# A state-space scan on one core: four of sixteen part products weighed by PE and ACT, six drives on GpSimd

### What is the reference?

```python
dt = jax.nn.softplus(jnp.einsum('blr,er->ble', dt_in, dt_proj_w) + dt_proj_b)
A = -jnp.exp(A_log)
def step(h, inp):
    dt_t, B_t, C_t, u_t = inp
    dA = jnp.exp(dt_t[..., None] * A)
    h = dA * h + (dt_t * u_t)[..., None] * B_t[:, None, :]
    y = jnp.einsum('bds,bs->bd', h, C_t)
    return (h, y)
_, ys = jax.lax.scan(step, h0, (T(dt), T(Bm), T(Cm), T(u)))
y = jnp.swapaxes(ys, 0, 1) + D_param * u
y = y * _silu(z)
return jnp.einsum('ble,de->bld', y, out_proj_w)
```

### What does the change do?

States 0, 4, 8 and 12 are no longer weighed by POOL. For them PE turns the state by transpositions (columns of 124 steps in four blocks, two blocks at a time into one new PSUM bank), ACT copies the turned blocks to SBUF with the scale C, which is then one number for each partition (two copies of 124x256 for each half of a state), and PE multiplies the turned blocks by the identity into y, which turns them back and adds them. C itself is loaded, turned by PE and copied by ACT once for each pair. POOL makes six drives (0, 4, 7, 8, 12, 15) in place of three; DVE makes ten. The states have 8 buffers in place of 4, the drives of POOL three in place of two. The gate becomes one instruction for both halves. On PE the direct term comes third, the output product of the pair before comes after part 3, and ACT keeps the output after state 9 in place of state 6.

The diff, without its empty lines:

```diff
--- before.py
+++ after.py
@@ -781,11 +781,15 @@
     DEPTH = 4
     RING = 8
-    POOL_DRIVES = (5, 10, 15)
+    TURNED = (0, 4, 8, 12)
+    POOL_DRIVES = (0, 4, 7, 8, 12, 15)
     LEAD = 4
+    SPARE = 3
     EARLY = 3
+    BLOCKS = ROWS
+    WEIGHED = [n for n in range(STATES) if n not in TURNED]
     DVE_DRIVES = [n for n in range(STATES) if n not in POOL_DRIVES]
-    NDVE, NPOOL = len(DVE_DRIVES), len(POOL_DRIVES)
+    NDVE, NPOOL, NTURN, NWEIGH = len(DVE_DRIVES), len(POOL_DRIVES), len(TURNED), len(WEIGHED)
     LAST = DVE_DRIVES[-1]
     with Scope(nc, "scan") as sc:
         slots, halves = range(SLOTS), range(KH)
@@ -798,16 +802,20 @@
         bc = [sc.sb(f"bc{r}", [P, 2, PAIR]) for r in range(RING)]
         drive = [sc.sb(f"drive{r}", [P, KH, PAIR]) for r in range(DEPTH)]
-        pdrive = [sc.sb(f"pdrive{r}", [P, KH, PAIR]) for r in range(2)]
-        state = [sc.sb(f"state{r}", [P, KH, PAIR]) for r in range(DEPTH)]
+        pdrive = [sc.sb(f"pdrive{r}", [P, KH, PAIR]) for r in range(SPARE)]
+        state = [sc.sb(f"state{r}", [P, KH, PAIR]) for r in range(RING)]
+        c_rows = [sc.sb(f"c_rows{s}", [STATES, 2, PAIR]) for s in slots]
+        c_cols = [sc.sb(f"c_cols{s}", [P, BLOCKS, STATES]) for s in slots]
+        rows = [sc.sb(f"rows{r}", [P, BLOCKS, DI]) for r in range(2)]
         part = [sc.sb(f"part{r}", [P, KH, PAIR]) for r in range(DEPTH)]
-        gated = [sc.sb(f"gated{k}", [P, PAIR]) for k in halves]
+        gated = sc.sb("gated", [P, KH, PAIR])
         out_sb = [sc.sb(f"out_sb{s}", [P, ROWS * D]) for s in slots]
         dtu_ps = sc.ctx.enter_context(nc.psum_tensor("scan.dtu_ps", [P, KH, 512], F32))
         decay_ps = [sc.bank(f"decay_ps{k}") for k in halves]
         decay = [bank[:, 0:PAIR].rearrange("p (b t) -> p b t", b=2) for bank in decay_ps]
-        y_ps = [sc.bank(f"y_ps{k}") for k in halves]
+        y_ps = sc.ctx.enter_context(nc.psum_tensor("scan.y_ps", [P, KH, 512], F32))
         out_ps = sc.bank("out_ps")
+        turn_ps = sc.bank("turn_ps")
         weights_in, a_ready, zeroed = (sc.sem(n) for n in ("weights_in", "a_ready", "zeroed"))
         primed, diag_ready = sc.sem("primed"), sc.sem("diag_ready")
@@ -818,6 +826,23 @@
                                 "summed"))
         gated_ready, out_done, out_kept = (sc.sem(n) for n in ("gated_ready", "out_done", "out_kept"))
         out_sent = [sc.sem(f"out_sent{s}") for s in slots]
+        c_in = [sc.sem(f"c_in{s}") for s in slots]
+        seen, c_turned, c_ready, turned, rows_ready, returned = (
+            sc.sem(n) for n in ("seen", "c_turned", "c_ready", "turned", "rows_ready", "returned"))
+        def columns(j):
+            return slice(j * HALF, (j + 1) * HALF)
+        def wait_free(eng, t, s, n):
+            if n < RING and is_job(t, s, 0):
+                return
+            where, before = ((t, s), n - RING) if n >= RING else (job_before(t, s), n + RING)
+            if before in TURNED:
+                eng.wait_ge(turned, (number(*where) * NTURN + TURNED.index(before) + 1) * 2)
+            else:
+                eng.wait_ge(parted, number(*where) * NWEIGH + WEIGHED.index(before) + 1)
         LAPS = STATES // RING
@@ -837,6 +862,9 @@
                     sp.dma_start(ins[s][:, :, :, :].rearrange("p x k c -> p (x k c)"),
                                  spill[bass.ds(number(t, s), 1)].rearrange("a p x k c -> (a p) (x k c)")
                                  ).then_inc(ins_in[s], 16)
+                    sp.dma_start(c_rows[s][:, :, :].rearrange("n x c -> n (x c)"),
+                                 rates[bass.ds(number(t, s), 1)].rearrange("a n x c -> (a n) (x c)")
+                                 ).then_inc(c_in[s], 16)
                 def load_rates(t, s, n):
@@ -846,7 +874,10 @@
                 def refill(t, s, n):
-                    sp.wait_ge(parted, number(t, s) * STATES + n + 1)
+                    if n in TURNED:
+                        sp.wait_ge(scanned, (number(t, s) * STATES + n + 1) * KH + KH)
+                    else:
+                        sp.wait_ge(parted, number(t, s) * NWEIGH + WEIGHED.index(n) + 1)
                     if n + RING < STATES:
                         load_rates(t, s, n + RING)
                     elif not is_job(t, s, PAIRS - 1):
@@ -862,7 +893,7 @@
                         refill(t, s, n)
                     if not is_job(t, s, 0):
-                        sp.wait_ge(gated_ready, number(t, s) * KH)
+                        sp.wait_ge(gated_ready, number(t, s))
                         if not is_job(t, s, PAIRS - 1):
                             load(*job_after(t, s))
                         store(*job_before(t, s))
@@ -883,13 +914,56 @@
                 pe.wait_ge(weights_in, 48)
                 pe.wait_ge(diag_ready, 3)
-                def add_up(t, s, n):
-                    pe.wait_ge(parted, number(t, s) * STATES + n + 1)
+                def add_up(t, s, n, first=False):
+                    pe.wait_ge(parted, number(t, s) * NWEIGH + WEIGHED.index(n) + 1)
                     for k in halves:
-                        last = pe.matmul(y_ps[k][:, 0:PAIR], ident[:, :], part[n % DEPTH][:, k, :], start=False,
-                                         stop=(n == STATES - 1))
+                        last = pe.matmul(y_ps[:, k, 0:PAIR], ident[:, :], part[WEIGHED.index(n) % DEPTH][:, k, :],
+                                         start=first, stop=(n == STATES - 1))
                     last.then_inc(summed, 1)
+                def add_direct(t, s):
+                    for k in halves:
+                        pe.matmul(y_ps[:, k, 0:PAIR], d_diag[k][:, :], ins[s][:, U, k, :], start=False, stop=False)
+                def turn_c(t, s):
+                    pe.wait_ge(c_in[s], t * 16 + 16)
+                    if not is_job(t, s, 0):
+                        pe.wait_ge(rows_ready, number(t, s) * NTURN * 2 - 2)
+                    pe.sem_inc(seen, 1)
+                    for j in range(BLOCKS):
+                        last = pe.transpose(turn_ps[0:HALF, j * STATES:(j + 1) * STATES], c_rows[s][:, 1, columns(j)],
+                                            ident[0:STATES, 0:STATES])
+                    last.then_inc(c_turned, 1)
+                def turn_state(t, s, n, half):
+                    at = number(t, s) * NTURN + TURNED.index(n)
+                    pe.wait_ge(scanned, (number(t, s) * STATES + n + 1) * KH + KH)
+                    if half == 1 or n != TURNED[0] or not is_job(t, s, 0):
+                        pe.wait_ge(rows_ready, at * 2 + half)
+                    if n == TURNED[0] and half == 0:
+                        pe.wait_ge(c_ready, number(t, s) + 1)
+                    if n == TURNED[-1] and half == 0 and not is_job(t, s, PAIRS - 1):
+                        pe.wait_ge(c_ready, number(t, s) + 2)
+                    for j in range(2):
+                        for k in halves:
+                            last = pe.transpose(turn_ps[0:HALF, j * DI + k * P:j * DI + (k + 1) * P],
+                                                state[n % RING][:, k, columns(2 * half + j)], ident[:, :])
+                    last.then_inc(turned, 1)
+                def turn_back(t, s, n):
+                    at = number(t, s) * NTURN + TURNED.index(n)
+                    pe.wait_ge(rows_ready, at * 2 + 2)
+                    for k in halves:
+                        for j in range(BLOCKS):
+                            last = pe.matmul(y_ps[:, k, columns(j)], rows[TURNED.index(n) % 2][0:HALF, j, k * P:(k + 1) * P],
+                                             ident[0:HALF, 0:HALF], start=False, stop=False, skip_group_check=True)
+                    last.then_inc(returned, 1)
                 def project(t, s):
@@ -899,24 +973,41 @@
                             for k in halves:
                                 at = b * L + half * HALF
                                 last = pe.matmul(out_ps[0:HALF, (2 * half + b) * D:(2 * half + b + 1) * D],
-                                                 gated[k][:, at:at + HALF], half_out[:, k, :], start=(k == 0),
+                                                 gated[:, k, at:at + HALF], half_out[:, k, :], start=(k == 0),
                                                  stop=(k == KH - 1))
                     last.then_inc(out_done, 1)
                 def pair(t, s):
+                    if is_job(t, s, 0):
+                        turn_state(t, s, TURNED[0], 0)
+                    turn_state(t, s, TURNED[0], 1)
                     if not is_job(t, s, 0):
-                        pe.wait_ge(gated_ready, number(t, s) * KH)
+                        pe.wait_ge(gated_ready, number(t, s))
                     pe.wait_ge(ins_in[s], t * 16 + 16)
-                    for k in halves:
-                        pe.matmul(y_ps[k][:, 0:PAIR], d_diag[k][:, :], ins[s][:, U, k, :], start=True, stop=False)
+                    add_up(t, s, 1, first=True)
+                    turn_state(t, s, TURNED[1], 0)
```

(92 more changed lines are left out.)

### What did one profiled run look like?

The page is one execution under the profiler, slowest core; times in us unless marked ns, Lnnn a source line. Parts: engine busy times, 40 slices in busy tenths (PEclk is TensorE's granted clock), DMA queues, the critical chain, the costliest instruction groups (busy, mean ns, idle before and its releaser), DMA issues. The chain is left out here.

```text
span 4337.5 us, 64117 instructions
## 1 busy us (share of the span) xinstructions
PE 3379.6 (78%) x17158; PEld 2067.1 (48%) x17158; DVE 3258.9 (75%) x4545; ACT 1803.6 (42%) x3223; POOL 2379.3 (55%) x1525
## 2 busy tenths in 40 slices
PE   7767875677777677777675866998798984999999
PEld 3433332233233233222233755777576773666666
DVE  5659997999999999999995775555454437555555
ACT  1217674444444444444442333554222333444443
POOL 5526666888998989989985751222221003222222
PEclk9878887988998999999997767999899995999999
DMA  1213335555655555556552220000000112322222
GB/s 56 59 53 127 146 132 190 191 194 189 211 191 192 196 194 198 202 190 198 190 194 64 82 65 20 22 22 21 20 16 14 36 35 61 68 67 64 62 61 51
DMA packets 201502, 471.09 MB, mean 109 GB/s; under 512 B 54760, under 2 KB 117336, under 8 KB 193240
## 3 DMA queue, kind: packets, MB, share of 16 engines
q1 hardware_dynamic: 201432, 470.23, 33.8%
HBM read 390.40 MB, written 79.74 MB: 108 GB/s over the span
## 5 line engine op out<-in xcount | busy, mean ns | idle before, releaser
L1056 POOL TENSOR_TENSOR scan.part<-scan.state,scan.bc 128x992 f32<-128x992 f32 x512 | 1158.6, 2288 | 166.2 <-DVE scan.state L1004 88.9
L890 PE MATMUL scan.y_ps<-scan.part,keep.ident 128*128 128x496 f32 x2048 | 970.6, 611 | 268.0 <-POOL scan.part L1056 267.8
L943 ACT ACTIVATE scan.decay_ps<-scan.ins,scan.a_neg 128x494 f32<-128x494 f32 x1024 | 689.9, 676 | 870.0 <-DVE scan.state L1004 870.0
L1004 DVE TENSOR_TENSOR_SCAN scan.state<-scan.decay_ps,scan.drive 128x496 f32<-128x496 f32 x832 | 929.7, 1166 | 0.0
L890 PEld LDWEIGHTS scan.y_ps<-scan.part,keep.ident 128*128 128x128 f32 x2048 | 373.6, 196 | 842.8 <-POOL scan.part L1056 525.2
L987 DVE TENSOR_TENSOR scan.drive<-scan.dtu_ps,scan.bc 128x992 f32<-128x992 f32 x416 | 483.6, 1163 | 7.1 <-ACT scan.dtu_ps L935 7.1
L2492 POOL TENSOR_TENSOR moe2.accT<-moe2.accT,moe2.wy 128x256 f32<-128x256 f32 x217 | 160.5, 740 | 526.0 <-DVE moe2.wy L2453 526.0
L2443 DVE TENSOR_SCALAR moe2.hid<-moe2.hid_ps,moe2.b 128x512 f32<-128x512 f32 x248 | 186.2, 751 | 201.8 <-PE moe2.hid_ps L1617 199.9
L2410 ACT ACTIVATE moe2.hid<-moe2.hid_ps,moe2.b 128x512 f32<-128x512 f32 x248 | 170.4, 687 | 365.5 <-PE moe2.hid_ps L1617 365.5
L1617 PE MATMUL moe2.hid_ps<-moe2.x_top,moe2.w_high 128*128 128x256 bf16 x992 | 273.5, 276 | 18.8 <-DVE moe2.x_low L1581 18.8
L913 PE MATMUL scan.y_ps<-scan.ins,scan.d_diag 128*128 128x496 f32 x128 | 114.5, 1049 | 212.2 <-DVE scan.gated L1011 189.0
(11 more groups left out here) (309 smaller groups left out, 6592.8 us busy)
## 6 DMA issues: line engine op xcount, KB each, us to landing
scan.bc<-rates SPq DMA_DIRECT2D x512, 496.0 KB, 4.3
scan.ins<-spill SPq DMA_DIRECT2D x32, 1488.0 KB, 7.9
spill<-min.kept SPq DMA_DIRECT2D x32, 992.0 KB, 3.8
moe2.gates<-spread SPq DMA_DIRECT2D x62, 512.0 KB, 6.2
spill<-min.steps SPq DMA_DIRECT2D x32, 496.0 KB
tok.xt<-xT SPq DMA_DIRECT2D x16, 512.0 KB, 8.5
tokens<-tok.h SPq DMA_DIRECT2D x16, 248.0 KB
tokens<-tok.xn SPq DMA_DIRECT2D x16, 248.0 KB
```

The source lines that it names most:

```text
L890: last = pe.matmul(y_ps[k][:, 0:PAIR], ident[:, :], part[n % DEPTH][:, k, :], start=False, stop=(n == STATES - 1))
L943: act.activation(decay[k][:, :, 1:L], dt[:, :, 1:L], ACT.Exp, scale=a_neg[:, k, n:n + 1]).then_inc(decay_ready, 1)
L1004: dve.tensor_tensor_scan(state[n % DEPTH][:, k, :], decay_ps[k][:, 0:PAIR], source[:, k, :], 0.0, ALU.mult, ALU.add).then_inc(scanned, 1)
L1056: pool.tensor_tensor(part[n % DEPTH][:, :, :], state[n % DEPTH][:, :, :], over_tiles(bc[n % RING][:, 1, :], KH), ALU.mult).then_inc(parted, 1)
```

### How long did it take before?

| | |
|---|---|
| median of three executions | 4331.56 us (4331.38 to 4335.94) |
| the profiled execution | 4339.35 us |
| its span | 4337.5 us |
| granted PE clock, mean over the span | 0.894 |
| stretch 760 to 2240 us, all of it in the scan stage (1480 us) | DVE busy 1480.00, POOL 1327.66, PE 1059.96, ACT 674.60, clock 0.91 |
| recurrence on DVE (L1004), 128x496 | 1024 times, mean 1166 and 1168 ns |
| drive on DVE (L987), 128x992 | 416 times, mean 1163 ns |
| gate on DVE (L1011), 128x496 | 64 times, median 659 ns |
| part on POOL (L1056), 128x992 | 512 times, mean 2288 ns |
| drive on POOL (L1046), 128x992 | 96 times, mean 2289 ns |

### What was predicted before the run?

DVE was taken to bound the scan stage: 46.7 us a pair plus waits of 0.8 and 1.9 made 49.4 us, 0.6 less than before, 19 us in all. Forecast 4310 us, range 4255 to 4372 us.

### Did it help?

Slower: a run takes 0.84% more time than it did.

The kernel after the change takes 4370.7 us (4364.36 to 4372.74, four executions) against 4332.1 us before (4331.38 to 4335.94, four executions): a ratio of 1.0084, 95% interval 1.0071 to 1.0097. It is slower by about 39 us. The profiled execution has a span of 4371.0 us, 33.5 us more than before, at a mean PE clock of 0.878 (0.894 before).

A forecast was written before the change was run, and what follows sets the result against it.

The forecast's parts named there:

- What moving the drives is worth: DVE's scan stage: three drives fewer take a pair from 50.0 to 46.7 us, 105 us over 32 pairs.
- what DVE then waits for ACT's decays: Scan stage: DVE waits about 0.8 us a pair after state 14 and about 1.9 us for state 9's decay.
- a way to a slower kernel, by PE's low clock: PE's clock stays low after idling at pair start: chain 3 us or more longer, 4380 us; slower by over 0.2%: 0.29.
- PE's chain: PE's work from scan 4 to the second half of state 4, transpositions through part 5: about 12.4 us.
- the first wait: DVE ahead of scan 9: its decay comes at about 13.9 us but is wanted by about 11.9, 2 us waiting.
- When DVE would want the decay of 9: In each pair, DVE wants the decay of state 9 by about 11.9 us after scan 4.
- the second wait: DVE ahead of scan 15: ACT's two weighing copies and dt*u copy precede that decay, about 0.8 us a pair.
- The rival that PE has too much to do: Theory raised after measuring: PE, 80% busy at clock 0.87, has too much work a pair whatever the order; no chance given.

### Why was the prediction wrong?

In what follows, scan n and the decay of n are those of state n, part n is its product with C that PE adds to y, and a pair is measured from one gate on DVE to the next.

- **What moving the drives is worth: right.** The prediction put a pair at 46.7 us without waits, by 2.17 us for two scans and 1.09 us for a drive. DVE's busy time fell by 101.4 us over 32 pairs (105 had been counted), and in a kernel whose waits had been removed a pair took 46.70 us.
- **The step that failed: what DVE then waits for ACT's decays. Right in both places, too small in both sizes.** The prediction counted 0.8 us ahead of scan 15 and about 1.9 us ahead of scan 9, 2.7 us a pair, which left 0.6 us of gain. Measured were 1.54 us and 2.71 us, 4.25 us in all, more than the 3.3 us that three drives save. 1.55 us more a pair is 50 us over 32 pairs, most of the way from the 4310 us forecast to the 4370.7 us measured. So the direction was wrong, though the time is still at the upper edge of the range of 4255 to 4372 us. The prediction also named a way to a slower kernel, by PE's low clock, with 51.5 us a pair; a pair took 51.15 us. That it came so close is in part luck: it had PE's chain behind scan 4 grow from 12.4 us by 3 us or more, where that chain came to 13.2 us and half of what was missing stood ahead of scan 15.
- **The main cause of the slowdown:** PE turns the second half of state 4 behind part 2, the turning back of state 0, the direct term, part 3, the output product and part 5, 13.2 us after scan 4. ACT, which works in its written order, stands 4.91 us for that block with the decay of state 9 behind it, and DVE needs that decay. Turning that half before part 3, with the same work on every engine, took the kernel from 4370.7 to 4316.6 us. Leaving PE's order and letting ACT write the decay of state 9 before that copy gave 4310.7 us, a ratio of 0.9932 to the kernel before on the same chip (the change: 1.0084). The block is late by its place in PE's order and by PE's half clock together, and taking away either one was enough to make the kernel faster than before: with the order left and PE kept at full clock there it took 4301.7 us, 1.8 us less a pair at this wait.
- **The term that was mis-sized at the first wait: PE's chain.** It was put at 12.4 us with every product at full clock (its terms, with 0.5 us for the last block, add up to 12.2), and half clock was kept for the other side of the forecast. Two errors of opposite sign hid each other. At full clock the chain is shorter than that: with 25 unused products in PE's idle time, at a clock of 1.00, it took 11.4 us and the wait was 0.93 us, not 2. The output product took 1.7 us (put at 2.4) and the turning back 1.8 (put at 2.0). In the change the clock then added 1.8 us: four transpositions and part 2 took 3.9 us instead of 2.2 at a granted clock of 0.50, that is 1.2 GHz. When DVE would want the decay of 9 was right: 11.9 us after scan 4. That PE would be slow there could be read before. In the kernel before, the first products after the gate, with four records, took 3.67 us after 6.70 us of idle time, where a part with four records took 1.93 us elsewhere:

```profile
1300.03 1.93 PE L890 MATMUL scan.y_ps<-scan.part,keep.ident 128*128 128x496 f32 x4 [2.55 <-POOL scan.part L1056]
...
1318.08 3.67 PE L913 MATMUL scan.y_ps<-scan.ins,scan.d_diag 128*128 128x496 f32 x4 [6.70 <-DVE scan.gated L1011]
```

  The change shortens that idle time (1.96 and 2.30 us) but does not remove it.
- **The term that was missing at the second wait.** Two copies and the copy of dt*u ahead of the decay of state 15 were put at 0.8 us; where nothing else came in, this wait was 0.91 us. In the change it was 1.54 us, since ACT also waited 0.52 us for state 12's block. PE had stood 2.17 us for an ACT copy and then did part 10 in 3.54 us at a clock of 0.51. In the kernel with the 25 unused products both kinds of pair occur: in 16 of 30 pairs part 10 took 1.93 us and the wait was 0.91, in the other 14 the half clock came again and the wait was 1.5 to 1.6. The prediction followed such a chain for state 4 only, and took no later block to be late.
- **The rival that PE has too much to do: fell.** PE was 80% busy in the stage. With the products added it was 87% busy, and the kernel was 69 us faster.
- **The waits are not independent.** Copying dt*u one state earlier alone gained 8 us (4362.4): the wait ahead of scan 15 fell to 0.52 us and the one ahead of scan 9 rose to 3.79, with the half clock reaching into the turning back of state 0. Together with the early turn it gained 47 us more than the early turn alone (4269.7 us). With PE kept busy besides, the kernel took 4248.8 us, a ratio of 0.9789 to the kernel before on the same chip.

### What carries over to other kernels?

An engine may feed the bottleneck and still have much idle time. Before it is given work that waits for a third engine, look at what stands behind that work in its order. Write down for each such instruction when its input comes and when the next urgent one is due, at every place of the loop and not only at the first. A chain on PE that follows an idle stretch is to be priced at the clock that the rows show right after such a stretch, not at that of its busy rows. A first, cheap remedy is to move the block that others wait for ahead of the sums that no one waits for.

### What did the runs show of the hardware that was not expected?

- In the kernel after the change PE's granted clock was 0.50 after waits as short as 1.96 and 2.30 us, with four transpositions (0.66 us) between them, and 0.51 after a single one of 2.17 us between transpositions; that wait itself still stood at 1.00 (1301.5 to 1303.5 us). The Trainium skill ("TensorE: Matmul & The Clock Gate", HAM oscillation) tells of a kernel that waits for data between its bursts of products, so that each burst starts at the lower clock. The trace agrees, with shorter waits than the 3 to 5 us given there.
- The length of a wait did not decide what followed it. With the 25 unused products a pair, PE waited the same 2.17 us ahead of part 10 in each of the 30 pairs, and part 10 took 1.93 us in 16 of them and up to 3.5 us in the others. After 1.59 us part 10 took 1.93 us in a pair of the kernel with state 4 turned early, and 2.67 us in one of the kernel that also copied dt*u early. What decides it stays open.
- 25 products of 128x128 by 128 columns a pair, whose results nobody reads, raised the mean clock in the stage from 0.87 to 0.97 and cost no time that could be seen.
- A copy of 124x256 from PSUM on ACT with a scale for each partition took 463 ns (median of 512), the plain copy of the same size in the kernel before 364 ns; the prediction had used the latter. Two in a row take 0.82 us.
